# Gated cross-attention block on one core: a new order of work within a slot, one of two row scalings on GpSimd, and a new fill

## What was changed

- TensorE: the slot begins with the next row's transposes (they stood before the feed-forward product), the feed-forward product stands last, and it does all high-part matmuls before it waits for the low part.
- GpSimd: the two additions of epsilon and the two powers of a slot become one of each, over twice as many values; GpSimd scales the second half of each row (`scale_last`), ScalarE the first.
- The attention gate is applied in the copy of the transposed probabilities, not to the reciprocals.
- VectorE and ScalarE: the slot's operations stand in another order; VectorE's key transpose now comes before the low part.
- Fill: slots 0 and 1 are written out by hand, with the first two rows transposed into two banks and copied by two engines, an early exponential, another order of loads, and keys of rows 4 and 5 transposed by TensorE.

```diff
         def squares(t0, n):
-            return not isinstance(t0, int) or 4 <= t0 + n < NB - 2
+            return not isinstance(t0, int) or 6 <= t0 + n < NB - 2
...
# GpSimd
+            def add_eps(i, kinds):
+                pool.tensor_tensor(ve[:, i, kinds], st[:, i, kinds, :, 2], eps[:, kinds], ALU.add).then_inc(ve_done, 1)
+            def power(i, kinds, k):
+                pool.wait_ge(ve_done, k)
+                pool.tensor_tensor(rstd[:, i, kinds], ve[:, i, kinds], minus_half[:, kinds],
+                                   ALU.pow).then_inc(rstd_done, 1)
+            def scale_last(n):
+                j = T - 1
+                pool.tensor_scalar(xs[:, n % R, j], x_in[:, n % N, j], rstd[:, norm1_at(n), 0, j:j + 1],
+                                   shift1[:, n % R, j:j + 1], ALU.mult, ALU.add).then_inc(xs1_done, 1)
...
# GpSimd, a slot: second residual, negmask, then
+                if exists(t0, r + 3):
+                    pool.wait_ge(stats1_done, t + 4)
+                if exists(t0, r - 2):
+                    pool.wait_ge(stats2_done, t - 1)
+                if kinds.start < kinds.stop:
+                    add_eps(r % R, kinds)
+                    power(r % R, kinds, t + 4)
+                    pool.wait_ge(rstd_done, t + 4)
+                if exists(t0, r + 3):
+                    shift(r + 3, t + 4)
...
+                if exists(t0, r + 3):
+                    scale_last(r + 3)
...
# ScalarE, fill
+            act.wait_ge(half_ready, 3)
+            act.activation(first_exp[:], one[:], ACT.Exp)
...
+            act.activation(wq_copy[:], wq_raw[:, 1], ACT.Copy,
+                           accum_out=row_sum[:, 1:2]).then_inc(wq_sum_done, 1)
+            act.dma_start(wf_raw[:], w_ffn.rearrange("(c p) i -> p c i", c=C)).then_inc(wf_loaded, DMA)
...
# ScalarE, a slot
+                    ffn_scaled(t-3), transposed_p(t-1), transposed_x(t+1), x1_hi(t-2), exps(t), m_step, scale_rows(t+3)
# VectorE, a slot
+                    y(t-3), moments x1(t-2), stats1(t+4), prob_recip(t-1), logits(t), key transpose, x1_lo(t-2), residual1(t-1)
# TensorE, fill: the part before slot 2
+            pe.wait_ge(wf_ready, 1)
+            for i in range(C):
+                for o in range(C):
+                    ins = pe.transpose(ffn_ps[i][:, o * P:(o + 1) * P], wf_c[:, o, i * P:(i + 1) * P], ident[:])
+            ins.then_inc(wft_psum, 1)
# TensorE, a slot
-                begins = isinstance(t, int) and t == 0
+                late = isinstance(t, int) and t == 2
+                if exists(t0, r + 1) and not late:
+                    transpose_x(t0, r + 1)
                 if exists(t0, r - 1):
+                    transpose_p(t0, r - 1)
...
-                if exists(t0, r + 1):
-                    transpose_x(t0, r + 1)
                 if exists(t0, r - 2):
-                    pe.wait_ge(lo_done, t - 1)
+                    pe.wait_ge(hi_done, t - 1)
...
-                    for j in range(T):
-                        for n, part in enumerate((x1_hi, x1_lo)):
+                    for n, part in enumerate((x1_hi, x1_lo)):
+                        if n == 1:
+                            pe.wait_ge(lo_done, t - 1)
+                        for j in range(T):
...
-            pipeline(pe, slot, {1: ffn_weights})
+            pipeline(pe, slot, 2)
```

More of the change, by code:

```diff
@@ L159, in flamingo_block @@
         xt_done = sem("xt_done")
+        xt_half_done = sem("xt_half_done")
         l_psum = sem("l_psum")
@@ L222, in flamingo_block, with pipeline @@
         MOVE_END = NB - 4
-        def pipeline(eng, slot, after={}):
-            for t in range(FIRST):
+        def pipeline(eng, slot, begin=0):
+            for t in range(begin, FIRST):
                 slot(t - t % N, t % N)
-                if t in after:
-                    after[t]()
             with eng.Fori(FIRST // N, LAST // N) as group:
@@ L385, in _, with scale_rows @@
+                if exists(t0, r - 2):
+                    pool.tensor_tensor(c2[:, (r - 2) % R], rstd[:, r % R, 1], gate_ffn[:],
+                                       ALU.mult).then_inc(c2_done, 1)
+                if exists(t0, r + 3):
+                    scale_last(r + 3)
+                if isinstance(t, int) and t == 1:
+                    pool.wait_ge(gate_ready, 2)
+            pipeline(pool, slot)
         @block.scalar
         def _(act):
[L387 to L395, removed]
+            def scale_rows(t0, n):
+                act.wait_ge(shift1_done, t0 + n + 1)
+                act.wait_ge(x_loaded[n % N], landed(t0, n))
+                at_least(act, xt_psum, t0 + n - 3)
+                act.activation(xs[:, n % R, 0], x_in[:, n % N, 0], ACT.Identity,
+                               scale=rstd[:, norm1_at(n), 0, 0:1],
+                               bias=shift1[:, n % R, 0:1]).then_inc(xs0_done, 1)
@@ L417, in _ @@
+            act.activation(wq_copy[:], wq_raw[:, 1], ACT.Copy,
+                           accum_out=row_sum[:, 1:2]).then_inc(wq_sum_done, 1)
+            act.dma_start(wf_raw[:], w_ffn.rearrange("(c p) i -> p c i", c=C)).then_inc(wf_loaded, DMA)
             keys_step(0, 1)
             m_step(0, 0, 1)
[L420 to L425, removed]
+            m_step(1, 0, 2, pt_ps)
@@ L431, in transposed_x @@
                 act.activation(x_t[:, n % 2], xt_ps[:], ACT.Copy).then_inc(xt_done, 1)
-            transposed_x(0, 0)
-            m_step(1, 0, 2)
-            for j in range(T):
[L436 to L441, removed]
+            transposed_half(1)
+            exps(0, 0)
+            keys_step(1, 2)
+            act.wait_ge(gates_loaded, 2 * DMA)
+            act.activation(g_tanh[:], g_raw[:], ACT.Tanh).then_inc(tanh_ready, 1)
+            scale_rows(0, 2)
+            act.wait_ge(tanh_ready, 1)
+            transposed_p(0, 0)
+            exps(0, 1)
+            m_step(0, 1, 3)
+            transposed_x(0, 2)
+            m_step(1, 1, 4)
+            scale_rows(0, 3)
+            act.wait_ge(wft_psum, 1)
+            for i in range(C):
+                ins = act.activation(wf_t[:, i], ffn_ps[i][:, 0:D], ACT.Copy)
+            ins.then_inc(wft_ready, 1)
+            scale_rows(0, 4)
             def slot(t0, r):
                 t = t0 + r
[L445 to L450, removed]
                 if exists(t0, r - 3):
@@ L463, in slot @@
                 if exists(t0, r):
[L464 to L472, removed]
+                    exps(t0, r)
                 if r % 2 == 0 and exists(t0, r + 2):
@@ L476, in slot, with moments, stats1 @@
                     m_step(1, (r // 2 + 1) % 2, t + 3)
[L477 to L480, removed]
                 if exists(t0, r + 3):
-                    for j in range(T):
-                        scale_rows(t0, r + 3, j)
-            pipeline(act, slot, {1: ffn_weights})
+                    scale_rows(t0, r + 3)
+            pipeline(act, slot, 2)
         @block.vector
         def _(dve):
-            def moments(src, st, i, k, done):
-                dve.bn_stats(st[:, k].rearrange("p j s -> p (j s)"),
+            def moments(src, i, k, kind, done):
+                dve.bn_stats(st[:, k, kind].rearrange("p j s -> p (j s)"),
                              src[:, i].rearrange("p j d -> p d j")).then_inc(done, 1)
-            dve.wait_ge(ident_ready, 2)
-            dve.tensor_copy(ident_r[:], ident[:]).then_inc(ident_r_ready, 1)
-            def stats1(n):
-                dve.wait_ge(x_loaded[n], DMA)
-                moments(x_in, st1, n, n, stats1_done)
+            def stats1(t0, n):
+                dve.wait_ge(x_loaded[n % N], landed(t0, n))
+                at_least(dve, mr1_done, t0 + n - 3)
+                moments(x_in, n % N, norm1_at(n), 0, stats1_done)
             step = [0]
@@ new lines, in prob_recip, with logits @@
+            def prob_recip(t0, n):
+                dve.wait_ge(exp_done, t0 + n + 1)
+                dve.reciprocal(recip[:, n % R], prob_sum[:, n % R]).then_inc(recip_done, 1)
+            def logits(n):
+                for j in range(T):
+                    ins = dve.tensor_tensor_reduce(out=neg_l[:, n % 2, j], in0=l_ps[:, j * K:(j + 1) * K],
+                                                   in1=neg_mask[:, n % 2, j], scale=1.0, scalar=3.0e38,
+                                                   op0=ALU.add, op1=ALU.min,
+                                                   accum_out=neg_max[:, n % R, j:j + 1])
+                ins.then_inc(logits_done, 1)
@@ new lines, in residual1 @@
+            def residual1(t0, n):
+                i = n % R
+                dve.wait_ge(pv_psum, t0 + n + 1)
+                dve.wait_ge(recip_done, t0 + n + 1)
+                at_least(dve, y_last_done, t0 + n - 3)
+                for j in range(T):
+                    ins = dve.scalar_tensor_tensor(out=x1[:, i, j], in0=pv_ps[:, j], scalar=recip[:, i, j:j + 1],
+                                                   in1=x_in[:, n % N, j], op0=ALU.mult, op1=ALU.add)
+                ins.then_inc(x1_done, 1)
```

(112 more changed lines are left out.)

269 lines of the change are left out of this document (132 added, 137 removed).

## What the kernel has to compute

```python
def ln(x): return (x - mean(x)) / sqrt(var(x) + 1e-5)

q = einsum('bsd,od->bso', ln(x), W) + b
logits = einsum('bqd,bkd->bqk', q, ctx) + (1 - mask) * -1e9
x = x + tanh(g_xattn) * einsum('bqk,bkd->bqd', softmax(logits), ctx)
x = x + tanh(g_ffn) * einsum('bsi,oi->bso', ln(x), sign(weight))
```

## The kernel as it stood

| | |
|---|---|
| median of 3 runs | 288.77 us (287.62 to 293.67) |
| profiled execution | 286.65 us, span 284.9 us |
| busy: TensorE, VectorE, ScalarE, GpSimd | 272.6, 248.5, 244.5, 214.4 us |
| ScalarE row scaling (L393) | 590 ns each, two a slot |
| GpSimd power (L329), two values a partition | 696 ns each, two a slot |
| GpSimd addition of epsilon (L324) | 192 ns each, two a slot |
| GpSimd second residual, 128x256 (L367) | 726 ns each, one a slot |
| VectorE product of the gate (L577) | 156 ns each, one a slot |
| VectorE key transpose (L611) | 493 ns each, one in two slots |

### Profiler output for the unedited kernel

How to read it: one execution, slowest core, us unless ns; L and a number is a source line. 1 busy time by engine, 2 the same in 40 slices (tenths; PEclk the granted TensorE clock), 3 DMA queues, 4 the chain that set the end, 5 groups by cost and what they waited for, 6 DMA issues and landing times.

```text
span 284.9 us, 9372 instructions
## 1 busy us (share of the span) xinstructions
PE 272.6 (96%) x2222; PEld 261.7 (92%) x2222; DVE 248.5 (87%) x815; ACT 244.5 (86%) x709; POOL 214.4 (75%) x585
## 2 busy tenths in 40 slices
PE   7689999999999999999999999999999999999982
PEld 6678999999999999999999999999999999999961
DVE  3587999999999999999999999999999999998882
ACT  0588999899999999999999999999999999999642
POOL 2556878878888888888878888888788878886543
PEclk9999999999999999999999999999999999999998
DMA  6917787787988888788787888888878888751212
GB/s 187 259 44 211 221 253 252 219 271 224 276 251 247 265 261 253 244 267 241 249 238 274 256 245 246 253 249 257 242 258 266 251 240 264 263 168 74 77 67 80
DMA packets 61762, 63.83 MB, mean 224 GB/s; under 512 B 24688, under 2 KB 38064, under 8 KB 61744
## 3 DMA queue, kind: packets, MB, share of 16 engines
q1 hardware_dynamic: 60896, 63.10, 72.2%
q10 hardware_dynamic: 848, 0.53, 0.7%
HBM read 32.15 MB, written 16.78 MB: 172 GB/s over the span
## 4 chain that ended last, share of the span: by engine, by line
PE 88%; ACT 3%; DVE 2%; issue 2%; DMA 2%; POOL 1%; POOLq 0%; SPq 0%; DVEq 0%; ACTq 0%
PE ffn_ps L747 22%; PE pv_ps L729 18%; PE l_ps L710 16%; PE ctx_ps L633 11%; PE x1t_ps L716 9%; PE xt_ps L669 6%; PE pt_ps L693 5%; DMA ctx_v<-in_ctx_dram 2%; ACT xs L393 1%; PE xt_ps L672 1%; DVE x_lo L588 1%; DVE c L577 1%; PE ctx_ps L623 1%; POOL y L367 1%; POOL rstd L329 0%
## 5 line engine op out<-in xcount | busy, mean ns | idle before, releaser
L329 POOL TENSOR_TENSOR rstd<-ve,minus_half 128x2 f32<-128x2 f32 x128 | 89.1, 696 | 10.0
L710 PE MATMUL l_ps<-m_sb,x_t 128*128 128x77 f32 x512 | 77.7, 255 | 0.8 <-ACT m_sb L406 0.5
L710 PEld LDWEIGHTS l_ps<-m_sb,x_t 128*128 128x128 f32 x512 | 74.6, 191 | 1.5 <-ACT x_t L431 0.8
L716 PE MATMUL x1t_ps<-ident,x 128*128 128x128 f32 x256 | 68.8, 273 | 0.0
L393 ACT ACTIVATE xs<-x_in,shift,rstd 128x256 f32<-128x256 f32 x126 | 68.1, 590 | 0.0
L729 PE MATMUL pv_ps<-ctx_v,p_t 77*128 77x256 f32 x256 | 66.2, 381 | 1.0 <-ACT p_t L448 1.0
L747 PE MATMUL ffn_ps<-wf_t,x_hi 128*128 128x256 f32 x256 | 55.6, 299 | 2.7 <-DVE x_lo L588 2.6
L588 DVE TENSOR_TENSOR x_lo<-x1t_ps,x_hi 128x512 fp32r<-128x512 f32 x64 | 44.2, 691 | 13.8 <-ACT x_hi L462 10.9
L596 DVE SCALAR_TENSOR_TENSOR x<-pv_ps,c,x_in 128x256 f32<-128x256 f32 x128 | 55.5, 475 | 0.6 <-PE pv_ps L729 0.6
L367 POOL TENSOR_TENSOR y<-ffn_scaled,x 128x256 f32<-128x256 f32 x64 | 46.4, 726 | 9.4 <-ACT ffn_scaled L455 9.1
L747 PE MATMUL ffn_ps<-wf_t,x_lo 128*128 128x256 f32 x256 | 50.8, 280 | 0.0
(11 more groups left out here) (53 smaller groups left out, 424.5 us busy)
## 6 DMA issues: line engine op xcount, KB each, us to landing
x_in<-in_x_dram SPq DMA_DIRECT2D x64, 256.0 KB, 2.9
out_dram<-y SPq DMA_DIRECT2D x64, 256.0 KB, 2.6
xs_r<-xs SPq DMA_DIRECT2D x56, 256.0 KB, 2.4
ctx_v<-in_ctx_dram SPq DMA_DIRECT2D x32, 154.0 KB
mask_in<-in_mask_BxSxS_ik_dram SPq DMA_DIRECT2D x32, 154.0 KB, 3.4
ctx_sq<-in_ctx_dram SPq DMA_DIRECT2D x116, 40.0 KB, 2.3
wq_raw<-in_L_xattn_W_dram ACTq DMA_DIRECT2D x1, 256.0 KB, 4.2
wf_raw<-in_L_ffn_weight_dram ACTq DMA_DIRECT2D x1, 256.0 KB, 5.2
```

The source lines that it names most:

```text
L329: pool.tensor_tensor(res[:, i], ve[:, i], minus_half[:], ALU.pow).then_inc(res_done, 1)
L710: ins = pe.matmul(l_ps[:, j * K:(j + 1) * K], x_t[:, r % 2, c, j * P:(j + 1) * P], m_sb[:, c, r % R], start=(c == 0), stop=(c == C - 1))
L716: ins = pe.transpose(x1t_ps[:, c, j * P:(j + 1) * P], x1[:, (r - 2) % R, j, c * P:(c + 1) * P], ident[:])
```

## On the chip

The kernel now needs 5.0% more time.

The changed kernel takes 302.36 us (median of 10 runs, 299.96 to 303.73) where the kernel before takes 287.31 us (10 runs). The ratio is 1.050, 95% interval 1.046 to 1.055: 5% slower, outside the predicted range.

A forecast was written before the change was run, and what follows sets the result against it. TensorE was taken to bound the kernel where the change acts. Fill gain 1.8 us, less 0.6 for keys, plus 0.9 at the end gave 2.1 us less; with a little for spread, 286.3 us, range 282.5 to 290.0.

The forecast's parts named there:

- The strongest way to a slower time: Steady slots: low part late behind the transpose and longer GpSimd chain, 0.15 us in each of 60 slots, 295.7 us.
- a steady slot could not change: Steady part: TensorE is full and the new order issues the same matmuls, so it can remove hardly anything from 4.08 us.
- GpSimd had room: GpSimd's slot: loses a 192 ns addition, shares part of a 696 ns power, gains a 0.5-0.7 us scaling, staying under 4.08.
- only just fits: VectorE's low part: ends about 1.75 us after the values start, against 1.52, with a 493 ns transpose ahead every other slot.
- what ScalarE and VectorE lose is off the path: Steady slots: removing a 590 ns scaling from ScalarE and a 156 ns product from VectorE is off the path.
- The fill: Kernel start: slot 2 begins 1.8 us earlier, held by VectorE's late centred feed-forward weights; more keys cost 0.6 us back.
- one more pair of keys: Fill on TensorE: the extra pair of keys costs 0.6 us of the gain back.
- The end: Kernel end: starting on the high part hides 0.5 us of the 1.42 us wait, and about 0.4 of two earlier waits.

## Looking back

### Why the prediction was wrong

The kernel was expected at 286.3 us, a little faster, and took 302.4 us. The strongest way to a slower time that was named, the low part coming late and GpSimd's chain being longer, is the one that came true, at 12.3 us over 48 slots instead of 9 us over 60; it was given a chance of 0.08. Two steps of the forecast failed: that GpSimd's chain stays under the slot because its busy time does, and that the low part still fits behind the key transpose.

**The main cause.** The new order lets several steps ask for their inputs earlier in the slot than before, while GpSimd, ScalarE and the load queue do not deliver them earlier. Above all, with the merged sum and power behind GpSimd's addition, a round of waits through GpSimd and ScalarE closes within one slot and takes 4.18 to 4.42 us, 4.28 on average where nothing else delays it, against the 4.04 us that TensorE needs; and VectorE's key transpose waits for its transfer ahead of the low part. With four pieces of order altered (VectorE's key transpose and its statistics of x last in the slot, the next row's transposes behind the query-weight product, ScalarE's scaling one slot later) and all the rest of the change kept, the kernel takes 288.8 us, 0.997 of the kernel before (0.993 to 1.001), against 1.050 with the change whole. So the loss lies in the order, and not in the work of the merged power, the scaling on GpSimd or the fill. The first three pieces are as in the kernel before; the place of the scaling is a new one.

**That a steady slot could not change, since TensorE was busy for 223.85 of 224.00 us.** The floor was right: undisturbed slots take 4.03 to 4.04 us. The step from a floor to a forecast was wrong. Between 24 and 248 us TensorE was idle for 6.5 us after the change, and 48 slots took 4.34 us each against 4.08. Full use of TensorE before said that the old order fed it in time, not that any order would. Nor is the busy time a good measure of its pace: with the key transpose last and the next row's transposes back in their old place it was busy for 222.30 us of the window, and its slots still took 4.27 us.

**That GpSimd had room, because its work stays under 4.08 us.** This step failed. The pieces were sized well. The scaling was estimated at 0.5 to 0.7 us and took 0.56. The merged power takes 1.02 us for four values where two of them took 0.70 each. GpSimd's own work is 3.42 us a slot (0.73 + 0.32 + 0.20 + 1.02 + 0.19 + 0.20 + 0.20 + 0.56). The test was the wrong one: a sum of busy time says nothing of a circle that passes through two engines. Shift, ScalarE's scaling, the feed-forward half behind it, GpSimd's addition, mask, sum, power, product and the next shift take 4.18 to 4.42 us round. With the key transpose last alone, the kernel took 296.6 us; with the next row's transposes also put back, 297.2 us; both with steady slots of 4.27 us, about the mean length of that circle. With a second scaling put into the circle of the changed kernel the slot became 4.75 us and the kernel 326.1 us.

**That the low part "only just fits".** This step failed too. The low part was counted as ready 1.75 us after the values matmul: 1.52 us as before and 0.49 us for the key transpose ahead of it, less some idle time of VectorE that it would fill (the kernel before shows 0.26 us of it in one slot). In most of the 28 slots with a key transpose it was ready after 1.9 to 2.4 us (1.55 to 3.17 over all). The term left out was that the transpose has an input of its own. Its keys come by a transfer issued in the slot before, and in 15 of 28 transposes they had not landed: 7.2 us of idle time ahead of it, and 10.3 us in which TensorE's weight loads waited for the low part. Moved alone in the kernel before, this transpose costs 5.1% (300.9 us). In the old place, about 2 us later in the slot, its wait was 0.2 us in all.

**That what ScalarE and VectorE lose is off the path.** True of the kernel before: 22 and 3 us less of busy time bought nothing. In the changed kernel ScalarE's scaling is on the path, as the 326.1 us with a second one show.

**The fill.** Slot 2's logits were expected 1.8 us earlier and began at 18.49 us instead of 20.20, 1.7 us earlier, held as forecast by the feed-forward weights (TensorE idled 2.2 us for them). With the 0.6 us for one more pair of keys, 1.2 us should have been left. The gain was not kept: the values of row 2 stand at 25.81 us against 26.23, and those of row 8 at 51.2 us against 50.7. With the key transpose last and the next row's transposes back behind the query-weight product, the values of row 2 stood at 24.36 us and those of row 8 at 49.87, 1.9 and 0.8 us earlier than before, so it was the new places of these two steps that took most of it. A fill that ends sooner pays only if the slots behind it can run at TensorE's pace.

**The end.** 0.9 us was expected. From the last values matmul to the end it is 8.87 us instead of 9.75, and the two slots ahead of it are 0.2 us shorter each, so a little more than forecast. TensorE's last wait of 1.42 us for the low part became one of 0.69 us for the high part, and the waits of 0.55 and 0.44 us before it are gone.

What stays open: the order was put back in steps, each on top of the one before, so the price of each alone is known only for the key transpose in the kernel before (15 us) and for its removal from the changed kernel (5 us). The prices don't add, since each delay hides behind another. Opening the circle alone never paid: with GpSimd's addition last in its slot the kernel took 308.8 us. Moving the scaling didn't either: in the changed kernel it led to 328.7 us, since the transfers behind the scaled rows then started later, and on top of the key transpose and the row transposes put back it led to 299.5 us, with VectorE waiting 16.8 us for x. Only with the statistics of x last as well did the loss go. Whether the circle has to be cut at all once the other three are back wasn't tried. The traces speak for it: with two of the three back VectorE waited only 3.7 us for x, and the slots were as long as the circle.

### What to carry to other kernels

When a change reorders a software pipeline, write down for each moved step when its input is ready and when it is now asked for, in slot time; busy shares can't show this. Look for circles of waits that close within one slot across two in-order engines, add up start to start along them, and compare with the bound engine's slot: merging two small operations can pull a step from one side of a wait to the other, so that a circle that had two slots for its round has only one. And never put an instruction with an input of its own (here a transfer) in front of one that the bound engine waits for, however short it is.

### What the runs showed of the hardware that had not been expected

GpSimd's power took 0.70 us for two values a partition and 1.02 us for four. From these two sizes alone an estimate is 0.16 us a value and a fixed 0.37 us, so merging the two saved 0.37 us of busy time a slot, and the order that came with it cost more. The same scaling of 128x256 values took 0.60 us on ScalarE and 0.56 us on GpSimd.

Three kernels in which TensorE waited for quite different things (the scaled rows, with the key transpose last; the scaled rows and the low part, with the key loads first in the queue; the transposed probabilities, with the next row's transposes also put back) had the same mean slot within 0.01 us over forty slots, 4.27 or 4.28 us. A fourth, the kernel before with the key transpose early, also came to 4.27 us over these forty slots without having the circle at all, so an equal mean is a hint and no proof. The distances from shift to shift tell them apart: 4.18 to 4.42 us in an order that repeats every eight slots under the circle, and in turn 4.0 to 4.1 and mostly 4.1 to 5.0 us without it.
